# A transformer block on one core: 84 products of a constant tile, and the tile, taken away

**Trace summary.** How to read it: one execution, slowest core, us unless ns; L and a number is a source line. 1 busy time by engine, 2 the same in 40 slices (tenths; PEclk the granted TensorE clock), 3 DMA queues, 4 the chain that set the end, 5 groups by cost and what they waited for, 6 DMA issues and landing times.

```text
span 233.6 us, 4708 instructions
## 1 busy us (share of the span) xinstructions
PE 214.5 (92%) x1756; PEld 176.4 (76%) x1756; DVE 152.0 (65%) x390; ACT 139.7 (60%) x269; POOL 102.6 (44%) x94
## 2 busy tenths in 40 slices
PE   7957888999889999999999999999989999899995
PEld 5846763444466889999998688999967569898994
DVE  1477999969748656868879427679974115535525
ACT  2221671557775856456555998825759796785551
POOL 8433014869801262585846264531534204432460
PEclk9999997559999999999999999999999999999999
DMA  6994589000000000620000003600010000001001
GB/s 174 390 435 188 172 232 229 5 2 0 6 2 0 3 0 22 187 65 4 0 3 4 2 3 111 181 27 0 3 47 4 3 0 3 0 3 45 0 3 46
DMA packets 10031, 15.19 MB, mean 65 GB/s; under 512 B 1057, under 2 KB 8553, under 8 KB 9753
## 3 DMA queue, kind: packets, MB, share of 16 engines
q1 hardware_dynamic: 8712, 13.28, 17.9%
q10 hardware_dynamic: 1296, 1.61, 2.4%
HBM read 7.45 MB, written 1.05 MB: 36 GB/s over the span
## 4 chain that ended last, share of the span: by engine, by line
PE 56%; DVE 18%; issue 7%; ACT 7%; DMA 4%; POOL 4%; SPq 3%; ACTq 0%; DVEq 0%; POOLq 0%
PE bank L1187 20%; PE bank L1417 10%; PE bank L1423 5%; PE bank L1261 5%; DVE neg_max L890 5%; PE bank L1309 4%; PE bank L1293 4%; SPq L298 2%; ACT probs L590 2%; PE bank L1204 2%; DMA wt<-w_tok_dram 2%; POOL factors L383 2%; PE bank L1378 2%; DMA q_st<-piece 2%; DVE stats L796 1%
## 5 line engine op out<-in xcount | busy, mean ns | idle before, releaser
L417 POOL TENSOR_TENSOR g_lo<-stage_o,g_hi 128x512 fp32r<-128x512 f32 x31 | 40.0, 1291 | 64.3 <-ACT g_hi L636 57.1
L890 DVE TENSOR_REDUCE neg_max<-bank 128x2 f32<-128x512 f32 x64 | 41.8, 685 | 9.8 <-PE bank L1261 9.4
L590 ACT ACTIVATE probs<-bank 128x512 f32<-128x512 f32 x64 | 35.5, 596 | 12.2 <-PE bank L1293 12.1
L920 DVE SCALAR_TENSOR_TENSOR stage_o<-bank,gate,stage_o 128x256 f32<-128x256 f32 x50 | 21.8, 478 | 24.4 <-PE bank L1423 23.9
L1187 PE MATMUL bank<-x2T_hi,wi_hi 128*128 128x256 f32 x128 | 37.5, 293 | 0.0
L1187 PE MATMUL bank<-x2T_lo,wi_hi 128*128 128x256 f32 x128 | 35.8, 280 | 0.0
L1187 PE MATMUL bank<-x2T_hi,wi_lo 128*128 128x256 f32 x128 | 35.8, 279 | 0.0
L630 ACT ACTIVATE stage_o<-bank,cols 128x256 f32<-128x256 f32 x64 | 26.7, 471 | 14.7 <-PE bank L1187 14.7
L636 ACT ACTIVATE g_hi<-stage_o 128x512 fp32r<-128x512 f32 x32 | 20.2, 632 | 15.5 <-PE bank L1423 14.9
L1261 PE MATMUL bank<-k_st,q_st 96*128 96x256 bf16 x128 | 26.2, 302 | 2.6 <-DVE neg_max L890 2.3
L1417 PE MATMUL bank<-wo_hi,g_hi 128*128 128x256 f32 x128 | 26.9, 292 | 0.0
(11 more groups left out here) (128 smaller groups left out, 419.7 us busy)
## 6 DMA issues: line engine op xcount, KB each, us to landing
q_st<-piece SPq DMA_DIRECT2D x24, 128.0 KB, 2.4
k_st<-piece SPq DMA_DIRECT2D x18, 128.0 KB, 2.4
wi_raw<-w_in_dram SPq DMA_DIRECT2D x1, 2048.0 KB, 12.8
wo_raw<-w_out_dram SPq DMA_DIRECT2D x1, 2048.0 KB, 17.0
xs<-xT_dram SPq DMA_DIRECT2D x4, 336.0 KB, 4.9
k_st<-piece ACTq DMA_DIRECT2D x6, 128.0 KB, 3.4
out_dram<-stage_o SPq DMA_DIRECT2D x3, 256.0 KB, 2.2
wa_raw<-w_attn_dram SPq DMA_DIRECT2D x1, 520.0 KB, 8.7
```

Source lines behind the costliest of these rows:

```text
L417: pool.tensor_tensor(g_lo[e % 2][:], g[e % 2][:], g_hi[e % 2][:].bitcast(F32), ALU.subtract).then_inc(s_glo, 1)
L590: act.activation(probs[:, h % (2 * G), :, :], both(ps_t[h % 2]), ACT.Exp, scale=SCALE).then_inc(s_exp, 1)
L890: dve.tensor_reduce(neg_max[:, :, h], both(ps_s[h % 2]), AX, ALU.max, negate=True).then_inc(s_max, 1)
L920: ins = dve.scalar_tensor_tensor(out=a[:, tt, :], in0=half(ps_expert(b, e), tt), scalar=gate[b % 2][:, tt, e:e + 1], in1=a[:, tt, :], op0= ...
```

**Timings so far.**

- time, median of 3 runs: 237.26 us (236.88 to 237.44)
- profiled execution, own time: 235.23 us
- profiled execution, span: 233.6 us
- TensorE matmuls busy: 214.5 us, 92% of the span, x1756
- TensorE weight loads busy: 176.4 us (76%)
- VectorE busy: 152.0 us (65%)
- ScalarE busy: 139.7 us (60%)
- GpSimd busy: 102.6 us (44%)
- mean granted TensorE clock: 0.969

**Computes.**

```python
def reference(x, ...):
    # _patchify: tokens (4, 256, 320); W (320, 256)
    h = jnp.einsum('bnf,fd->bnd', tokens, W)
    h = (h - mu) * jax.lax.rsqrt(var + EPS) * gamma
    # attention on the twice normalised tokens, per image
    qkv = (zn @ W_qkv + b_qkv).reshape(b, n, 3, H, DH)
    scores = jnp.einsum('bhqd,bhkd->bhqk', q, k) * scale
    attn = jax.nn.softmax(scores, axis=-1)
    msa = jnp.einsum('bhqk,bhkd->bhqd', attn, v)
    h = h + (z + msa_cat @ W_proj + b_proj)
    # experts: router softmax, top 2 of 8
    #   gelu(x2 @ w_in[e] + b_in[e]) @ w_out[e] + b_out[e], weighted by its probability
    h = h + moe(_layernorm(h), ...)
    return h
```

**Patch.** The tile `ones_b`, its memset on VectorE, its semaphore and every call of `spin` are removed. All other instructions keep their order on each engine.

```diff
-        ones_b = sb("ones_b", [P, N], BF16)
...
-        s_spin = sem("s_spin")
...
-            dve.memset(ones_b[:], 1.0).then_inc(s_spin, 1)
             link(dve.memset(wa_hi[:, :, OR + E:OR + P].bitcast(F32), 0.0))
...
-            def spin(n):
-
-                for _ in range(n):
-                    pe.matmul(ps_t[0][:, 0:N], ones_b[:, 0:P], ones_b[:], start=True, stop=True)
-
-            pe.wait_ge(s_spin, 1)
-            spin(24)
             tok(0)
-            spin(12)
             tok(1)
             zn_transposes(0)
-            spin(20)
             qk_product(0, 0)
             qk_product(0, 1)
             zn_transposes(1)
             v_product(0)
-            spin(4)
             qk_product(1, 0)
             qk_product(1, 1)
-            spin(4)
-            spin(2)
             v_product(1)
-            spin(6)
             for h in range(3):
                 scores(0, h)
-            spin(2)
             scores(0, 3)
-            spin(2)
             for h in range(4, 7):
                 scores(0, h)
-            spin(2)
             for h in range(7, 10):
                 scores(0, h)
-            spin(2)
             scores(0, 10)
             max_transposes(0, 0)
-            spin(2)
             scores(0, 11)
             scores(0, 12)
-            spin(2)
             for h in range(13, 16):
                 scores(0, h)
             scores_t(0, 0)
```

**Outcome.** The kernel now needs 0.75% more time.

| | before | after |
|---|---|---|
| median | 237.07 us (236.41 to 239.71, 14 runs) | 239.45 us (237.32 to 241.15, 14 runs) |
| profiled execution, span | 233.6 us | 235.8 us |
| mean granted clock in it | 0.969 | 0.957 |

Ratio 1.0075, 95% interval 1.0043 to 1.0107: slower by 0.75%, about 1.8 us; 2.4 us between the medians. The forecast was 240.2 us, between 236.7 and 244.5.

What follows compares the result with a forecast made beforehand. Bound to about 60 us by a chain through VectorE, transfers and short TensorE work, then by busy TensorE. Sum: 237.3 + 1.5 + 2.0 - 0.9, with some 0.3 for a later half-clock end: 240.2 us, 8 in 10 between 236.7 and 244.5.

Steps and rivals of the forecast that it cites:

- A delay at the front: Up to about 60 us a chain binds, then TensorE is busy nearly without a break; a delay reaches the end almost whole.
- The token product at the slow clock: First 12 token products on the chain, 2.86 us, run TensorE's slow start: loss between 0 and 2.9 us, taken as 1.5.
- The transposes and q and k products: Behind the token products the clock probably falls again; chain loses up to 0.7 and 1.6 us, others as much; taken 2.
- The pairs between the scores: Unread products between scores at half clock stand on the chain, one pair for 0.43 us and another; gain about 0.9 us.
- The half clock among the scores: From 42 to 50 us the clock is 0.50 already, nothing left to lose; some 0.3 us for a later end.
- The rival named for a time not slower: Real products keep the clock up behind the first, half a microsecond lost, spins leave the chain: 236.8 us; faster 0.14, same 0.08.

**Why the prediction was right on the whole, and where its terms were wrong.**

**The main cause.** Without the 24 unread products ahead of them, the first token products run at about half speed. TensorE starts slow and becomes fast only after it has worked for a while. Before, 24 unread products did that work while the token weights were still under way, and the 12 token products that head the critical chain took 2.86 us. Without them they took 5.50 us, with the same data and the same wait for the weights, and VectorE's first statistics came 2.57 us later (11.65 us against 9.08). With only these 24 taken away the kernel was 1.11% slower (0.46 to 1.76%), about 2.6 us; with only these 24 kept it was no slower than before (ratio 1.0016, 0.9974 to 1.0057). With the 24 cut to one column each the token products still took 4.92 us, so it is not the mere issue of instructions. The mean granted clock is no guide here: with only the 24 taken away it was 0.971 in the profile, and 0.941 with only the 24 kept, the faster of the two kernels. The Trainium skill, TensorE: Matmul & The Clock Gate, "What's actually happening", says that the throttled clock is the default state and activity releases it. The trace agrees: 5.50 against 2.86 us is a factor of 1.92.

**The direction and the time.** The prediction was slower, 240.2 us in 236.7 to 244.5; the measured time was 239.45 us, 0.75% slower. That it came within 0.8 us is in part luck, as two terms were wrong in opposite directions: the slow token product was put too low by 1.1 us, and the half clock at the q and k products too high, by 1.4 to 1.8 us as far as it reached the scores. A delay at the front was said to reach the end almost whole, and the profiles bear that out: 2.57 us at VectorE's first statistics, 2.2 us at the end.

**The token product at the slow clock, taken at 1.5 us.** Mechanism right, size too small: it cost 2.6 us. The prediction took half of what it allowed, as if the clock rose in the middle of the first 12 products. But in three of the five profiled executions without the full 24 they took 5.4 to 5.5 us, about twice their 2.69 us at full speed, and in the five the first statistics came 2.6, 2.6, 2.6, 2.0 and 1.6 us later than before. The bound that the prediction gave, up to 2.9 us, was nearly reached.

**The transposes and q and k products, taken at 2.0 us.** The fall of the clock was forecast and came: 0.50 from about 19 to 26 us, and 24 products in 5.27 us. The step that failed was to charge it whole to the chain. The transposes still ran at the full clock (0.66 us). Between VectorE's first statistics and the first scores the kernel after took 23.75 us, and 23.40 us in a second execution, against 23.20 before; so 0.2 to 0.6 us. In the kernel before, the first image's products had idle time behind them, in which TensorE waited 1.42 us for the second image's normalisation, and after the change by the second image's q product the clock was full again (1.63 us, 1.64 before). Keeping only the 48 products from the token product to the scores gave no gain that shows (ratio 1.0081 with them, 1.0082 without, each known to 0.9 us). Beside the first 24, though, they saved about 1.2 us (ratio 0.9952 with 72 products kept, 1.0016 with 24), most of it in the profiles behind the start of the scores. So what this stretch is worth over the whole kernel stays open between nothing and some 1.2 us.

**The pairs between the scores, taken at a gain of 0.9 us.** With them alone taken away the kernel was 0.48% faster (0.10 to 0.87%), 1.1 us, so sign and size of the time fit. The mechanism does not: the two pairs stood in the chain of waits, 0.54 and 0.43 us, but when they went the next weighted product started no earlier (49.25 us against 49.00). VectorE's small cast behind the last maximum grew from 0.66 to 1.06 us, and the subtraction behind it ended 0.03 us after GpSimd's running instructions, as before. The Trainium skill, SBUF — State Buffer, "SBUF: two separate sides", says that VectorE and GpSimd share a port pair, and that between GpSimd and a VectorE instruction in a two-port mode, or with two inputs in SBUF beside a GpSimd instruction that reads it, whichever starts first holds the pair for the whole instruction. The trace agrees for the subtraction, which has two such inputs: 1.19 us beside GpSimd's 128x512 subtractions, with a median of 0.18 us over its 8 executions. The cast took 1.06 us beside a busy GpSimd and the next one 0.17 beside an idle one. The profile of the kernel without the pairs ends only 0.4 us earlier than the one of before; where the rest of the 1.1 us comes from stays open.

**The half clock among the scores, taken as given.** It was counted as the same in both kernels, with 0.3 us for a later end. But it moves from execution to execution of the same kernel. The changed kernel reached its first output transposes 28.77 us after the first scores in one execution and 30.21 in another; in the first the clock rose during the first weighted product (1.59 us), in the second 3 us later, behind it (1.94 us). The first profile shows a loss of 2.2 us at the transposes, the second 3.3, and behind them the second lost another 1.8 us, with a further half-clock stretch near 175 us. So the 0.9 us that seemed given back between the scores and the transposes in the first comparison did not come again, and the share of the profile differences that belongs to the change has to be read ahead of the scores, or from many runs.

**The rival named for a time not slower** (the clock stays up behind the first product, half a microsecond lost, 236.8 us) fell at its first step: the first product alone lost 2.6 us.

**What to carry to other kernels.**

Unread products on TensorE are worth what they save on the first real product that is on the critical chain and would meet the slow clock; here 24 placed in a wait for weights saved 2.6 us, 48 further on saved nothing that shows without these 24 and about 1.2 us beside them, and 12 between products paced by another engine cost about 1 us. Before counting an instruction in the chain as a gain, look at what else would hold the next step, here a GpSimd instruction. And compare profiles up to the first place where the clock changes by chance; behind it, one execution proves little: two of the same kernel differed by 2.9 us in span (235.8 and 238.7).

**What the runs showed of the hardware that was not expected.**

- The granted clock in the record was 1.00 from the start in every profile, while the first products ran at half speed (12 token products in 5.50 us, at full speed 2.69); the record shows no half clock before its first change.
- The first rise came at different times for the same instructions. The 24 products of ones took 4.29 us in one execution and 5.30 in another, in which all 24 ran slow. The Trainium skill, TensorE: Matmul & The Clock Gate, "What's actually happening", says that the number of slow products varies from run to run, depending on the phase at the start; these two numbers agree.
- The clock fell where TensorE was not idle. In the kernel before it fell between 38 and 39 us, while TensorE was busy 1.42 of the 2 us ahead:

```profile
36.00:38.00 2.00, 1.42 (x9) 0.54 (x8) 1.98 (x4) 0.00 (x0) 1.88 (x2) 1.00 1.08 277
38.00:39.00 1.00, 0.72 (x4) 0.31 (x4) 0.95 (x4) 0.00 (x0) 0.00 (x0) 0.70 0.98 264
```

(Columns: us, TensorE products, weight loads, VectorE, ScalarE and GpSimd busy with their counts, granted clock, DMA share, GB/s.) And in a second execution of the changed kernel it fell to half at about 176 us, with TensorE busy throughout from 174 to 180 us, behind three microseconds in which it was busy for 1.93. The first execution had the same 1.93 us there, and no such stretch.
- A subtraction of 16 elements per partition on VectorE took 1.19 us while GpSimd ran its 128x512 operations, with a median of 0.18 us over its 8 executions in the kernel.
